# Loading an input through two issue queues instead of one in an eight-core attention kernel

**Profile.** One profiled execution on the slowest core, in us unless ns is written; L12 is line 12 of the kernel. 1 busy time (PEld: TensorE's weight loads), 2 busy tenths in 40 slices (PEclk: granted clock), 3 DMA queues, 4 the chain that ended last, 5 costly groups with the idle time before them and its releaser, 6 DMA issues. The chain is left out here.

```text
span 271.9 us, 9150 instructions; the slowest of 8 cores (269.8 to 271.9 us)
## 1 busy us (share of the span) xinstructions
PE 227.0 (83%) x3202; PEld 170.4 (63%) x3202; DVE 201.3 (74%) x1026; ACT 167.6 (62%) x507; POOL 153.3 (56%) x208
## 2 busy tenths in 40 slices
PE   0259398979999999999999897949999777998993
PEld 0255276737787868687777684839888773855331
DVE  1547998636778988989889785885878745575995
ACT  1020388949986768677688944846886654335453
POOL 4244994959758595959585942683555430020453
PEclk9999779999999999999999999997999997999999
DMA  6995135442433322420000000000000000000002
GB/s 140 269 310 170 39 134 175 134 130 83 106 105 84 87 83 76 112 69 2 4 5 2 5 2 0 4 0 0 2 2 2 0 0 0 4 0 0 0 2 81
DMA packets 18869, 16.47 MB, mean 61 GB/s; under 512 B 2869, under 2 KB 17158, under 8 KB 18822
## 3 DMA queue, kind: packets, MB, share of 16 engines
q1 hardware_dynamic: 18688, 15.86, 20.5%
q10 hardware_dynamic: 134, 0.02, 0.1%
HBM read 11.66 MB, written 4.20 MB: 58 GB/s over the span
## 5 line engine op out<-in xcount | busy, mean ns | idle before, releaser
L170 POOL TENSOR_TENSOR rs<-ve,halfneg 128x4 f32<-128x4 f32 x32 | 33.0, 1032 | 48.9 <-DVE ve L162 48.6
L1016 ACT ACTIVATE E<-S,smin 128x140 f32<-128x140 f32 x128 | 51.0, 402 | 6.2 <-DVE smin L954 5.2
L912 POOL TENSOR_TENSOR FR<-E,erec 128x280 f32<-128x280 f32 x64 | 41.0, 656 | 6.4 <-DVE erec L963 6.1
L1081 PE MATMUL PP<-keep,FR 128*112 128x128 f32 x256 | 37.3, 279 | 3.6 <-DVE PT L943 2.2
L954 DVE CUSTOM_DVE_ANT_0 S<-SP,tab 128x140 f32<-128x140 f32 x128 | 32.8, 294 | 4.7 <-PE SP L1069 4.7
L1081 PEld LDWEIGHTS PP<-keep,FR 128*112 128x112 f32 x256 | 26.8, 133 | 13.6 <-issue 7.3
L943 ACT ACTIVATE PT<-PP 112x512 f32<-112x512 f32 x32 | 18.9, 591 | 16.9 <-PE PP L1081 16.8
L1069 PE MATMUL SP<-KEY,Q 32*32 32x140 f32 x1024 | 23.0, 287 | 2.0 <-PEq L381 1.2
L1016 ACT ACTIVATION_READ_ACCUMULATOR E<-S,smin 128x1 f32 x128 | 24.2, 189 | 0.0
L943 DVE COPY PT<-PP 112x512 f32<-112x512 f32 x32 | 21.9, 685 | 0.0
L1069 PEld LDWEIGHTS SP<-KEY,Q 32*32 32x32 f32 x1024 | 13.9, 103 | 9.0 <-issue 6.6
(11 more groups left out here) (321 smaller groups left out, 596.0 us busy)
## 6 DMA issues: line engine op xcount, KB each, us to landing
V<-values SPq DMA_DIRECT2D x72, 56.0 KB
att<-in_x SPq DMA_DIRECT2D x4, 512.0 KB, 7.9
xT<-in_xt SPq DMA_DIRECT2D x4, 512.0 KB, 13.9
values<-vtok SPq DMA_DIRECT2D x9, 224.0 KB, 2.8
tab<-bias_table SPq DMA_DIRECT2D x8, 210.0 KB
bias_table<-far SPq DMA_DIRECT2D x3, 210.0 KB
EW<-in_expw SPq DMA_DIRECT2D x1, 512.0 KB
out<-oT SPq DMA_DIRECT2D x4, 128.0 KB, 1.8
```

What stands on the lines that cost most here:

```text
L170: inc(nc.gpsimd.tensor_tensor(rs[k][:, m, :], ve[k][:, m % 2, :], halfneg[:], ALU.pow), f"rs{k}")
L912: nc.gpsimd.tensor_tensor(frames[:, g % DEEP], E[:, g % DEEP], erec[:, g % DEEP, :].unsqueeze(2).broadcast_to([P, 2, NK]), ALU.mult).then_ ...
L1016: nc.scalar.activation(E[:, g % DEEP, t, :], S[:, g % DEEP, t, :], ACT.Exp, bias=smin[:, g % DEEP, t:t + 1], scale=-1.0, accum_out=esum[:, ...
L1081: ins = nc.tensor.transpose(PP[g % 2][0:CHK, at:at + P], FR[:, g % DEEP, (2 * t + c) * CHK:(2 * t + c + 1) * CHK], ident)
```

**Starting point.**

| | before |
|---|---|
| time, three runs | 274.36, 286.35, 286.58 us (median 286.35) |
| time of the profiled execution | 273.66 us |
| span of its slowest core | 271.9 us (cores: 269.8 to 271.9) |
| busy: PE / DVE / ACT / POOL | 83% / 74% / 62% / 56% |
| DMA | 16.47 MB, mean 61 GB/s |
| x loads: issue to landing, least / median / most | 4.7 / 7.9 / 10.3 us |

**Computes.**

```python
x = x + conv_block(group_norm(x))      # layer norm, 7x7 neighbourhood attention with a
                                       # relative bias, projection, two-layer feed-forward
t = tokens(x)
t = t + linear_attention(layer_norm(t))
t = t + mixture_of_experts(layer_norm(t))   # 8 experts, top 2
```

**Modification.** Parts 1 and 3 of `X` and the stacked weights are issued by ScalarE, behind its four small loads; parts 0 and 2, the constants and everything else stay with SyncE. Sizes, destinations and semaphores are the same.

```diff
             @block.sync
             def _(sp):
-                for c in range(XPARTS):
+                for c in range(0, XPARTS, 2):
                     part = slice(c * TOK // XPARTS, (c + 1) * TOK // XPARTS)
                     sp.dma_start(X[:, part], x[:, part]).then_inc(x_in[c], 16)
                 sp.dma_start(keep[:], kept).then_inc(kept_in, 16)
-                sp.dma_start(prep_in[:], prep).then_inc(prep_ready, 16)
                 sp.wait_ge(pool_set, 1)
...
                 act.dma_start(own_band[:], own).then_inc(small_in, 16)
+                for c in range(1, XPARTS, 2):
+                    part = slice(c * TOK // XPARTS, (c + 1) * TOK // XPARTS)
+                    act.dma_start(X[:, part], x[:, part]).then_inc(x_in[c], 16)
+                act.dma_start(prep_in[:], prep).then_inc(prep_ready, 16)
                 act.wait_ge(column_steps, PICK_TURNED)
```

**After the run.** Run time went up by 2.1%.

The change makes the kernel slower: the ratio to the kernel before is 1.0206, 95% interval 1.015 to 1.0262, so whether it is by more than 2% is not settled. The times are 277.48, 279.37 and 280.72 us against 273.64 and 274.36 us before. The profiled execution took 279.37 us, the span of its slowest core is 277.6 us (cores: 273.3 to 277.6), where before it was 271.9.

What follows compares the result with a forecast made beforehand. It took the DMA engines to limit the first 20 of 272 us; x 2 us later, less 1.5 us slack, was summed as +0.4 us, giving 274.7 us from 273.66 and the nearest measured 274.36, range 273.0 to 287.0.

Steps and rivals of the forecast that it cites:

- only the start matters: The change acts on the first 20 of 272 us, where the DMA engines are the limit.
- the shorter issue on SyncE frees nothing: SyncE's four issues take 1.87 us, long before the data come; halving that frees nothing that ends last.
- the two queues would share the DMA engines evenly: After the first queue's 0.54 MB both share evenly, so ScalarE's 1.05 MB are through after 2.64 MB instead of 2.1.
- the term for the late end of x: At the start, constants and x transposed run beside x; x, statistics and group variance come about 2 us later.
- The strongest way to the slower side: First queue served ahead of ScalarE's: x ends some 4 us later; less 1.5 us slack, about 277 us, within 2%.
- The slack of 1.5 us in front of the scale: GpSimd is at `columns` until 17.51 us before `gn_scale`, so some 1.5 us of the variance's delay disappear.
- `columns` sets the earliest start of the scale: `columns` caps the faster side: with x earlier nothing comes sooner unless the small loads do.
- the weights stay off the path: Stacked weights landed near 15.3 us, stay about there, and are not used before `gn_scale`.
- the sum: Total of the start's terms, given as +0.4 us: x 2 us later, some 1.5 us of it absorbed at `columns`.

**Why the prediction was wrong.**

The main cause: the DMA engines worked the large loads off about in the order in which the two issuing engines had issued them. Behind the four small loads ScalarE issued parts 1 and 3 of x from 2.4 us, when SyncE had already issued parts 0 and 2 and the constants (1.39 MB) and was issuing x transposed. Parts 1 and 3 came behind the first and beside the last. The power that gives the normalisation's scale started 4.0 us later in the mean of the cores (20.65 instead of 16.69 us), and the rest of the kernel moved along: from that instruction to the end it is 254.27 us, before 253.95. The proof is a pair of runs that differ in one wait. With parts 1 and 3 first in ScalarE's queue and issued at 0.74 us, VectorE began with part 0 at 6.2 to 8.2 us and went on to part 1 without a wait; issued at 2.4 us with nothing ahead in that queue, part 1 came at 11.8 to 14.2 us.

Point by point:

- That only the start matters, and that the shorter issue on SyncE frees nothing, was right: 1.87 us of issue for four parts became 0.85 for two, VectorE's first statistics started at 5.84 us in the mean instead of 5.98, and the scale started later all the same.
- That the two queues would share the DMA engines evenly once both had loads is the step that failed; the prediction itself said that no row showed it. It let the first queue move 0.54 MB before the second began; the second had its first 0.1 MB only when the first had moved 1.3 to 1.6 MB. In the first 8 us ScalarE's queue moved 0.00 to 0.23 MB and SyncE's 0.73 to 1.49. Even sharing came later (on core 4, 0.88 and 0.77 MB from 12 to 16 us), when the first queue had x transposed in it. So the term for the late end of x, 2 us, was too small: VectorE saw the last part 4.1 us later on core 4 (16.50 instead of 12.40), and 2.8 to 8.5 us later over the eight cores, 5.0 us in the mean.
- The strongest way to the slower side, the first queue served ahead with x some 4 us later, was named, and it comes near what happened. On core 4, from whose rows it was worked out, its terms fit: x 4.1 us later and the scale 2.6 us later (17.45 to 20.08). Its price of about 277 us was too low for the slowest core; the profiled execution took 279.37. On core 1 the scale was late by 7.4 us (16.87 to 24.23); that core had moved only 0.73 MB in 8 us.
- The slack of 1.5 us in front of the scale was read from one core; in the mean it is 1.1 us, as x came 5.0 us later and the scale 3.96. That `columns` sets the earliest start of the scale was right on all eight cores before, on some in a way that was not seen. On cores 0, 3, 4 and 7 GpSimd went from `columns` straight to the scale. On cores 1, 2, 5 and 6 it then waited 0.3 to 1.6 us for the variance, but there a VectorE instruction of one column in front of the variance had itself ended with `columns`: on core 1 it took 1.30 us and ended at 16.53 us, `columns` at 16.54; on core 4, where it ran before `columns`, it took 0.16 us. With the change x alone sets the scale, 3.6 us behind the start of the last part's statistics on every core.
- That the weights stay off the path was right in so far as nobody waits for them. With the weights alone on ScalarE's queue the scale started at 17.70 us, 1.0 us later than before, so that move costs something too, and the sum had nothing for it. Whether their bytes beside x do it, or x transposed, which SyncE then issued 0.3 to 0.9 us sooner, is not separated.
- The sum carries +0.4 us where its terms, 2 less 1.5, leave 0.5. That slip changes nothing.

The Trainium skill, in "DMA: Bandwidth & Descriptors", section "Issuing engines are not separate DMA queues", says that loads of all issuing engines run on the same 16 DMA engines and that several issuers save issue time alone. The trace agrees in the issue time, 0.85 instead of 1.87 us on SyncE, and x was complete no sooner. The Trainium skill, in the same page's section "Queues, rings and completion order", has each DMA engine take turns between the queues, packet by packet. In the bytes moved this case shows turns only once the earlier loads are gone; for the first 1.0 to 1.6 MB the second queue got almost nothing, and the measurement decides. Whether the second queue's work had reached the DMA engines by then no run shows.

The first explanation, that the small loads hold up the queue behind them, fell: without the two of them that have 52 short rows each, the other two were through by 6.5 us at the latest, and part 1 still came at 11.1 to 13.3 us. With the small loads back and SyncE's constants and x transposed issued only after ScalarE's parts, the scale started at 15.8 to 18.4 us on seven of eight cores again (before 15.9 to 17.5), and the kernel was at a ratio of 1.008 (1.0009 to 1.0152).

What stays open: which part of the hardware keeps the order, and why single cores load slowly at first (0.69 to 0.73 MB in 8 us on one or two cores of three of the runs with two queues, never under 1.05 MB on the traced cores of the kernels that load x by one). That adds to the time of the slowest core.

**What to carry to other kernels.**

In this kernel a second issuing queue did not put a load beside those issued earlier on the first; with the DMA engines busy, what counted was when each large load was issued, over both queues together. So list the loads by the time of issue, and put what is needed first there first: here an issue 1.6 us later cost part 1 of x at least 5.5 us on core 4 (8.71 to 14.17). Read slack on all cores, since the slowest core after a change need not be the one whose page is shown (core 4 before, core 1 after), and ask what held the instruction that is waited for.

**What the runs showed of the hardware that was not expected.**

- The point at which the second queue begins follows the bytes issued before it on the other queue and not the clock: about 1.0 MB where parts 0 and 2 of x (1.05 MB) were ahead, though reached at 6 to 11 us by the core, 1.3 to 1.6 MB where the constants were ahead too, and from the start where both queues issued at 0.74 us.
- Later issues took longer, most on the core that loaded slowly: on core 1 of the changed kernel two issues of x by ScalarE took 3.87 us and two of x transposed by SyncE 4.12 us, on core 4 1.10 and 1.27, against 0.85 us for two of x at the start. That the loads outstanding are the reason is not shown.
- A VectorE instruction of one column that fell beside GpSimd's `columns` ended with it, in the kernel before on four cores: 0.44 to 1.30 us instead of 0.16. With the constants issued late it happened again, on core 0 with 1.41 us (ended at 16.95, `columns` at 16.96). So `columns` can hold the scale through VectorE as well. Why the two end together is not shown.
- x is not the only gate of the scale. With parts 1 and 3 issued ahead of the small loads, x was complete by about 12 us, and the variance on core 4 still started at 19.01, 5.6 us behind the landing of the small loads (13.39), because TensorE's average over groups stands behind the matmuls of the bias table in its program. In the kernel before, core 4 shows the same distance (10.19 to 15.76). To have x earlier and the small loads later won nothing (ratio 1.0186).
